# Layer norm's row normalisation on ScalarE instead of VectorE in a fused attention and feed-forward kernel

## The diff under test

The four normalising operations of a turn go from VectorE to ScalarE. Instead of subtracting the mean and multiplying by the inverse root, ScalarE computes scale * x + bias, with the inverse root as scale and minus the mean times the inverse root as bias. VectorE makes the four biases of a token in one small operation. On ScalarE the new work stands between two evictions of `weighed(k, 0, 0, 2)` and the squares of tile 4. The order of everything else on every engine is as before.

```diff
+        lsh = sbuf("lsh", [P, TILES])
@@ ScalarE
+            def normalise(k):
+                if k.unit(-1) is None:
+                    return
+                act.wait_ge(S["lsh_ready"], k.v)
+                for t in range(TILES):
+                    last = fn(xn[:, t, :], xn[:, t, :], ACT.Identity, scale=lny[:, t:t + 1], bias=lsh[:, t:t + 1])
+                last.then_inc(S["xn_ready"], 1)
@@ ScalarE, turn
                 write_mask(k, 2)
                 weighed(k, 0, 0, 2)
+                normalise(k)
                 squares(k, 4, 1)
                 squares(k, 4, 2)
                 weighed(k, 0, 2, 4)
@@ VectorE, norm_tokens
                     if i < RSQRT_STEPS:
                         rsqrt_step(i, lny[:, :], lss[:, :], lnt).then_inc(S["ln_chain"], 1)
                     else:
-                        for t in range(TILES):
-                            last = nc.vector.tensor_scalar(xn[:, t, :], xn[:, t, :], mv[:, t, 0:1], lny[:, t:t + 1], ALU.subtract, ALU.mult)
-                        last.then_inc(S["xn_ready"], 1)
+                        nc.vector.scalar_tensor_tensor(out=lsh[:, :], in0=mv[:, 0:TILES, 0], scalar=-1.0, in1=lny[:, :],
+                                                       op0=ALU.mult, op1=ALU.mult).then_inc(S["lsh_ready"], 1)
```

More of the change, by code:

```diff
@@ L208, in program @@
         mw_loaded qkv_loaded ffn_loaded tabb_loaded tab_ready
-        xsa_ready x_moved xsf_ready qk_full sq_ready prod_ready ss_ready norm_ready join_done rot_ready xn_ready
+        xsa_ready x_moved xsf_ready qk_full sq_ready prod_ready ss_ready norm_ready join_done rot_ready lsh_ready xn_ready
         gate0_full gate0_read val0_full val0_read banks_open mask_ready sc_full sc_used negm_ready p_ready psum_ready rinv_ready pn_ready attn_full x1_ready out_full
```

## The computation

```python
for i in range(DEPTH):                                     # DEPTH = 6
    x = attn_layer(shift_tokens(x), Wqkv[i], ...) + x      # 16 heads of 64, windows of 32 tokens
    x = ffn_layer(shift_tokens(x), ln_g[i], ln_b[i], W1[i], b1[i], W2[i], b2[i]) + x

def ffn_layer(x, g, bln, W1, b1, W2, b2):
    mu = x.mean(-1, keepdims=True)
    var = ((x - mu) ** 2).mean(-1, keepdims=True)
    xn = (x - mu) / jnp.sqrt(var + 1e-05) * g + bln        # the change is in (x - mu) / sqrt(...)
    hg = xn @ W1 + b1
    a, gate = jnp.split(hg, 2, -1)
    return a * jax.nn.gelu(gate, approximate=False) @ W2 + b2
```

## Baseline

| what | value |
|---|---|
| median of 3 runs | 1759.97 us |
| the profiled execution, its own time | 1758.0 us |
| its span in the profile | 1756.2 us |
| granted TensorE clock, mean | 0.982 of full speed |
| TensorE busy (matmul) | 1628.3 us, 93% |
| VectorE busy | 1553.3 us, 88% |
| GpSimd busy | 1151.7 us, 66% |
| ScalarE busy | 1145.0 us, 65% |
| chain that ended last, by engine | TensorE 64%, VectorE 14%, issue 11%, GpSimd 6%, ScalarE 3% |

### Its profile

One profiled execution on the slowest core, in us unless ns is written; L12 is line 12 of the kernel. 1 busy time (PEld: TensorE's weight loads), 2 busy tenths in 40 slices (PEclk: granted clock), 3 DMA queues, 4 the chain that ended last, 5 costly groups with the idle time before them and its releaser, 6 DMA issues.

```text
span 1756.2 us, 45931 instructions
## 1 busy us (share of the span) xinstructions
PE 1628.3 (93%) x18866; PEld 957.6 (55%) x18866; DVE 1553.3 (88%) x3026; ACT 1145.0 (65%) x1939; POOL 1151.7 (66%) x542
## 2 busy tenths in 40 slices
PE   6799999999999999999999999898998999989988
PEld 4555555555554555555555555455555555555556
DVE  7998989999889998999979999898998989889984
ACT  4767558576675686665756667667576676676753
POOL 3776665776667765768647676575764867657661
PEclk8999999999999999999999999999999999999999
DMA  4110110110101111001011010111100101101010
GB/s 115 49 25 2 24 48 6 49 32 7 24 2 51 24 39 25 11 15 49 5 49 34 6 25 1 52 25 38 25 16 10 49 2 25 37 1 25 1 49 25
DMA packets 78672, 48.22 MB, mean 27 GB/s; under 512 B 6240, under 2 KB 73984, under 8 KB 78464
## 3 DMA queue, kind: packets, MB, share of 16 engines
q1 hardware_dynamic: 78464, 45.28, 9.9%
HBM read 19.83 MB, written 1.05 MB: 12 GB/s over the span
## 4 chain that ended last, share of the span: by engine, by line
PE 64%; DVE 14%; issue 11%; POOL 6%; ACT 3%; POOLq 0%; DMA 0%; DVEq 0%; ACTq 0%
PE banks L518 18%; PE banks L432 14%; PE banks L503 8%; PE banks L455 6%; PE banks L570 5%; PE banks L487 4%; PE banks L471 3%; PE banks L582 2%; POOL rot L1639 2%; DVE ms L1271 2%; DVE rot L1268 2%; DVE xn L1358 2%; POOL rot L1651 2%; POOL pn L1661 2%; DVE sm L1314 1%
## 5 line engine op out<-in xcount | busy, mean ns | idle before, releaser
L1651 POOL TENSOR_TENSOR rot<-rot,ny 128x1024 f32<-128x1024 f32 x191 | 365.7, 1920 | 211.3 <-DVE ny L1104 206.7
L1639 POOL TENSOR_TENSOR rot<-rot,ms 128x1024 f32<-128x1024 f32 x191 | 451.2, 2362 | 52.3 <-DVE ms L1271 52.3
L432 PE MATMUL banks<-wqk,xsa 128*128 128x512 f32 x768 | 406.5, 627 | 18.1 <-DVE ms L1271 17.1
L1661 POOL TENSOR_TENSOR pn<-sm,rinv 128x1024 f32<-128x1024 f32 x96 | 184.3, 1920 | 270.1 <-DVE rinv L1331 269.8
L833 ACT ACTIVATE sq<-banks 128x512 f32<-128x512 f32 x384 | 223.8, 598 | 174.8 <-PE banks L432 174.8
L518 PE MATMUL banks<-yT,mh 128*128 128x512 f32 x736 | 334.8, 592 | 0.0
L1268 DVE TENSOR_TENSOR rot<-banks,tab 128x512 f32<-128x512 f32 x384 | 261.7, 681 | 10.6 <-ACT sq L833 10.6
L895 ACT ACTIVATE yT<-banks 128x512 f32<-128x512 f32 x384 | 208.6, 597 | 82.7 <-PE banks L503 82.7
L1271 DVE TENSOR_TENSOR ms<-banks,tab 128x512 f32<-128x512 f32 x384 | 261.2, 680 | 0.0
L455 PEld LDWEIGHTS banks<-consts,rot 128*128 128x128 f32 x1536 | 179.9, 141 | 139.3 <-issue 104.3
L1278 DVE TENSOR_REDUCE ss<-sq 128x16 f32<-128x1024 f32 x192 | 229.1, 1203 | 3.3 <-ACT sq L833 3.2
(11 more groups left out here) (139 smaller groups left out, 2146.1 us busy)
## 6 DMA issues: line engine op xcount, KB each, us to landing
x_win<-x_tok SPq DMA_DIRECT2D x144, 128.0 KB, 2.5
wqk<-in_wqks SPq DMA_DIRECT2D x24, 256.0 KB, 3.3
wv_s<-in_wvt SPq DMA_DIRECT2D x6, 512.0 KB, 4.3
wo_s<-in_wo SPq DMA_DIRECT2D x6, 512.0 KB, 5.6
x_win<-x_tok SPq DMA_DIRECT2D x48, 64.0 KB, 2.1
x_win<-x_tok SPq DMA_DIRECT2D x48, 48.0 KB, 2.1
w_s<-in_w SPq DMA_DIRECT2D x6, 341.0 KB, 3.0
w_s<-in_w SPq DMA_DIRECT2D x6, 192.0 KB, 3.0
```

The costliest lines, as they stand in the source:

```text
L432: mm(ps[:, (g * 4 + n) % 3, :], xsa[:, c:c + P], wqk[:, n * 512:(n + 1) * 512], start=True, stop=True).then_inc(S["qk_full"], 1)
L1639: g.tensor_tensor(rot[:, off % 2, heads, :], rot[:, off % 2, heads, :], ms[:, heads, :], ALU.add).then_inc(S["join_done"], 1)
L1651: g.tensor_tensor(rot[:, off % 2, heads, :], rot[:, off % 2, heads, :], ny[:, off % 2, heads].unsqueeze(2).to_broadcast([P, H, E]), ALU.mu ...
```

## On the chip

Run time went down by 4.0%.

| | before | after |
|---|---|---|
| median | 1760.03 us (4 runs) | 1688.82 us (1687.67 to 1690.14, 4 runs) |
| ratio after / before | | 0.9599, 95% interval 0.9583 to 0.9616 |
| span of the profiled execution | 1756.2 us | 1685.7 us |
| TensorE busy | 1628.3 us | 1606.1 us |
| TensorE idle (span less busy) | 127.9 us | 79.6 us |

The kernel is 71 us faster, 4.0%. In the profile the span is 70.5 us shorter: 48.3 us are idle time of TensorE and 22.2 us are matmul time, though the matmuls are the same.

What follows compares the result with a forecast made beforehand. The prediction took TensorE, 93% busy outside its waits for VectorE, as the bound, so idle time removed shortens the kernel: 1760 - 53 (waits) + 13 (given back) = 1720 us, range 1700 to 1744 us in 8 of 10 cases.

Steps and rivals of the forecast that it cites:

- the sum: Whole kernel: 1760 us less 53 us of TensorE waits, plus 13 us given back, makes 1720 us.
- give-back: A quarter of the saved waits, 13 us, returned because TensorE meets other waits sooner and ScalarE's squares come 1.6 us later.
- the prediction's reading of one stretch: At L1358, 840.30 to 844.51 us: four row operations hold VectorE 4.71 us, read as waiting out two GpSimd instructions.
- ScalarE's side: Four operations on ScalarE take 1.6 to 1.9 us; rows ready at about 842.8 instead of 844.9, before TensorE needs them.
- the feared way to slower: In-order ScalarE stands still for late scale and bias; TensorE loses 1.6 us in 23 turns: about 1797 us; slower, chance 0.05.
- The waits taken away: TensorE's 39.2 us wait at L554 and about 14 of 17.1 us at L432 go: 53 us.

## Afterwards

### Why the prediction was wrong

The forecast was faster, 1720 us with a range of 1700 to 1744; measured were 1688.82 us, a gain of 71 us instead of 40. Of the 31 us that the forecast lacked, the profiles put 22 down to matmul time, which the sum left out, and 8 to idle time, which it took too small because of its give-back.

**The main cause** is that VectorE stood still behind GpSimd, and TensorE behind VectorE. The four row operations took 4.71 us on VectorE, while GpSimd ran two instructions of 1.9 and 2.35 us; with GpSimd held back until they were done, and nothing moved to another engine, they took 1.07 us and the kernel 1675.09 us. The change gets its gain by taking from VectorE the instructions that stood still; the instructions that come next, which read PSUM, run beside GpSimd at their usual 0.69 us. That the gain hangs on VectorE's time was shown by putting four equal operations back on it behind the changed code: 1762.09 us, no gain left, though the rows came as early as in the changed kernel. From there the gain reaches TensorE in two ways: less waiting (48.3 us), and matmuls that no longer run at half the clock behind the waits (22.2 us).

**That VectorE waits out GpSimd** was the prediction's reading of one stretch, and it was right. The Trainium skill, page "SBUF — State Buffer", section "SBUF: two separate sides", calls the pair of ports that the two engines share an exclusive lock held for a whole instruction; the trace agrees: VectorE's second operation ended at 842.29 us, just behind GpSimd's first instruction (842.21), its third at 844.59, just behind GpSimd's second (844.51), and its fourth started only at 844.51.

**ScalarE's side** came as forecast: four operations in 1.64 us (1.6 to 1.9 were forecast), rows ready 2.5 us behind the last step of the inverse root, and hardly a wait of TensorE for them, 3.7 us in all. So the feared way to slower, ScalarE standing still for a late bias, did not show.

**The waits taken away** were put at 53 us: all 39.2 us that TensorE waits for the rows and 14 of the 17.1 us that it waits for the product that VectorE makes next. They fell by 35.5 and 11.1 us, and TensorE's idle time by 48.3 us in all. This term was close, and slightly too large.

**The give-back of 13 us is the first step that failed.** The prediction gave back a quarter of the waits, for TensorE running into other waits sooner and for ScalarE's squares coming later. Nothing was given back: TensorE's other waits stayed as they were (22.4 us before and 22.8 after for the shifted features, 7.8 and 7.2 for the scaled queries and keys). VectorE gained 4.5 us in each turn, more than the 3 us by which TensorE's turn got shorter (71.1 us before, 68.1 us after, from the first to the last transposition of rows over 22 turns), so what hangs on VectorE came sooner too: GpSimd's wait for its inverse roots fell by 84 us, and VectorE's own wait for TensorE's scores rose from 22.4 to 37.8 us. ScalarE's squares, which now come behind the four new operations of 1.64 us, held VectorE 11.6 us in all against 10.6 before.

**The clock is the second step, the larger one, and it was missing from the sum.** The prediction counted only TensorE's idle time and took the time of its matmuls, 1628.3 us, as fixed. It fell by 22.2 us. At or behind waits for the rows of 0.8 to 2.2 us the granted clock fell to half in 13 of 23 turns; with one more fall in the last turn, 25.6 us of clock were missing from 100 us on. In the changed kernel it is one fall and 1.7 us. The wait alone does not decide it: in four turns TensorE waited 2.2 us for the rows and the clock stayed full. With six idle matmuls filling the wait in the kernel before, and VectorE as late as ever, the kernel took 1739.4 us, 18 us less. The page before had a sign of it: a mean granted clock of 0.982, and projections of 627 ns in the mean, where matmuls of the same shape at L518 took 592. (Of these 35 ns the change took 16 away.) Without the give-back and with the measured 22 us for this term the sum would have been 1760 - 53 - 22 = 1685 us, against 1688.82 measured.

### What to carry to other kernels

Where a VectorE instruction lasts several times as long as its like elsewhere, look at what GpSimd does beside it before you move it: a wait that lets GpSimd start about 1 us later was worth more here (82 us) than moving the work to another engine (71 us). When you cost a wait of TensorE that recurs, read the granted clock in the few us behind it as well; here it added nearly half again to the idle time saved. And to learn whether a result's arrival or an engine's time is what counts, put the engine's time back as unread work: the wait may only stand in front of the next one.

### What the hardware showed that I had not expected

- Between these two forms of VectorE's instruction there was no difference: four scalar_tensor_tensor with a broadcast second input stood still behind GpSimd just as long as four tensor_scalar (medians 1165 and 1132 ns, against 340 ns with GpSimd held back).
- It is not only large instructions. In the changed kernel a step of the inverse root on 128x32 that takes 0.19 us elsewhere falls beside GpSimd's instruction of 810.20 to 812.56 and takes 0.72 us; in the mean this line went from 186 ns before to 238. The four row operations no longer stand still on VectorE, but something small now does in their place. From the timeline and the groups of VectorE's work after:

```profile
811.89 0.72 DVE L1109 SCALAR_TENSOR_TENSOR nt<-nt 128x32 f32<-128x32 f32 x1
```

```profile
L1109 DVE SCALAR_TENSOR_TENSOR nt<-nt 128x32 f32<-128x32 f32 x96 | 22.8, 238 | 1.2
```

- TensorE was 93% busy over the span, and its granted clock still fell to half in 13 of 23 turns at or behind waits of 0.8 to 2.2 us.
